# Contiguous q, k, v; all row maxima of a window pair by one instruction; the last sample's x added by VectorE

### Which function is being tuned?

```python
def _conv1x1_relu(x, w, b):
    y = jnp.einsum('oc,bchw->bohw', w, x) + b[None, :, None, None]
    return jax.nn.relu(y)
# h = group norm of x
q = _conv1x1_relu(h, wq, bq).transpose(0, 3, 2, 1)   # b w h c
k = _conv1x1_relu(h, wk, bk).transpose(0, 3, 2, 1)
v = _conv1x1_relu(h, wv, bv).transpose(0, 3, 2, 1)
attn = jnp.einsum('bwhc,bwgc->bwhg', q, k) / sqrt(C)
attn = jax.nn.softmax(attn, axis=-1)
out = jnp.einsum('bwhg,bwgc->bwhc', attn, v).transpose(0, 3, 2, 1)
x = x + _conv1x1_relu(out, wfc, bfc)
```

### What was edited?

q32, q_hi, q_lo, k32, k_hi, k_lo and v32 are laid out as C x PAIR x H, so that one window's rows are contiguous; the instructions that read q, k and v from PSUM read every second element there. The scores of both windows lie in one tensor of two banks, one semaphore tells that all are there, and one VectorE instruction takes the maxima of both. In the last sample VectorE applies bias and ReLU in PSUM and adds to x in place, and the chunks are stored when all are done; the accumulating DMA of that sample is gone.

```diff
@@ -67,18 +67,18 @@
         xn = [sb(f"xn{n}", [C, H, PAIR]) for n in range(2)]
         x_hi = [sb(f"x_hi{n}", [C, H, PAIR], F16) for n in range(2)]
         x_lo = [sb(f"x_lo{n}", [C, H, PAIR], F16) for n in range(2)]
-        q32, k32 = sb("q32", [C, H, PAIR]), sb("k32", [C, H, PAIR])
-        q_hi = [sb(f"q_hi{n}", [C, H, PAIR], F16) for n in range(2)]
-        q_lo = [sb(f"q_lo{n}", [C, H, PAIR], F16) for n in range(2)]
-        k_hi = [sb(f"k_hi{n}", [C, H, PAIR], F16) for n in range(2)]
-        k_lo = [sb(f"k_lo{n}", [C, H, PAIR], F16) for n in range(2)]
-        v32 = [sb(f"v32_{n}", [C, H, PAIR]) for n in range(2)]
+        q32, k32 = sb("q32", [C, PAIR, H]), sb("k32", [C, PAIR, H])
+        q_hi = [sb(f"q_hi{n}", [C, PAIR, H], F16) for n in range(2)]
+        q_lo = [sb(f"q_lo{n}", [C, PAIR, H], F16) for n in range(2)]
+        k_hi = [sb(f"k_hi{n}", [C, PAIR, H], F16) for n in range(2)]
+        k_lo = [sb(f"k_lo{n}", [C, PAIR, H], F16) for n in range(2)]
+        v32 = [sb(f"v32_{n}", [C, PAIR, H]) for n in range(2)]
 
         fv_hi = [sb(f"fv_hi{n}", [128, PAIR * HALVES, C], F16) for n in range(2)]
         fv_lo = [sb(f"fv_lo{n}", [128, PAIR * HALVES, C], F16) for n in range(2)]
         probs = [[sb(f"probs{n}_w{w}", [128, HALVES, H]) for w in range(PAIR)] for n in range(2)]
         pT_hi, pT_lo = (sb(name, [128, PAIR, HALVES, H], F16) for name in ("pT_hi", "pT_lo"))
-        negmax = [sb(f"negmax_w{w}", [128, HALVES]) for w in range(PAIR)]
+        negmax = sb("negmax", [128, PAIR, HALVES])
         sums = [sb(f"sums_w{w}", [128, HALVES]) for w in range(PAIR)]
         rsum = [sb(f"rsum_w{w}", [128, HALVES]) for w in range(PAIR)]
 
@@ -104,9 +104,10 @@
 
         q_ps, k_ps, vf_ps, u_ps = bank("q_ps"), bank("k_ps"), bank("vf_ps"), bank("u_ps")
         q_hw, k_hw, v_hw = (t[:, :].rearrange("c (h w) -> c h w", w=PAIR) for t in (q_ps, k_ps, vf_ps))
+        q_wh, k_wh, v_wh = (t[:, :].rearrange("c (h w) -> c w h", w=PAIR) for t in (q_ps, k_ps, vf_ps))
         u_hw = u_ps[:, :].rearrange("c (w h) -> c h w", w=PAIR)
-        s_ps = [bank(f"s_ps{w}") for w in range(PAIR)]
-
+
+        s_ps = ctx.enter_context(nc.psum_tensor("s_ps", [128, PAIR, HALVES, H], F32))
         t_ps = ctx.enter_context(nc.psum_tensor("t_ps", [128, PAIR, HALVES, H], F32))
 
 
@@ -122,14 +123,13 @@
         q32_done, k32_done, v32_done = sem("q32_done"), sem("k32_done"), sem("v32_done")
         fv_hi_done, fv_lo_done = sem("fv_hi_done"), sem("fv_lo_done")
         q_hi_done, q_lo_done, k_hi_done, k_lo_done = sem("q_hi_done"), sem("q_lo_done"), sem("k_hi_done"), sem("k_lo_done")
-        s_in_psum = [sem(f"s_in_psum_w{w}") for w in range(PAIR)]
-        max_done = [sem(f"max_done_w{w}") for w in range(PAIR)]
+        s_in_psum, max_done = sem("s_in_psum"), sem("max_done")
         exp_done = [sem(f"exp_done_w{w}") for w in range(PAIR)]
         rsum_done = [sem(f"rsum_done_w{w}") for w in range(PAIR)]
         probs_done = [sem(f"probs_done_w{w}") for w in range(PAIR)]
         t_in_psum = sem("t_in_psum")
         pT_hi_done, pT_lo_done = sem("pT_hi_done"), sem("pT_lo_done")
-        u_in_psum, y_done = sem("u_in_psum"), sem("y_done")
+        u_in_psum, relu_done, y_done = sem("u_in_psum"), sem("relu_done"), sem("y_done")
         sample_done, x_added = sem("sample_done"), [sem(f"x_added{c}") for c in range(CHUNKS)]
 
         pieces_done = sem("pieces_done")
@@ -201,10 +201,12 @@
                         sp.wait_ge(x_added[c], (s + 1) * 16)
                         store(s, buf, c)
                         load(s + 2, buf, c)
-            for s in (B - 2, B - 1):
-                for c in range(CHUNKS):
-                    sp.wait_ge(x_added[c], (s + 1) * 16)
-                    store(s, s % 2, c)
+            for c in range(CHUNKS):
+                sp.wait_ge(x_added[c], (B - 1) * 16)
+                store(B - 2, 0, c)
+            sp.wait_ge(y_done, N)
+            for c in range(CHUNKS):
+                store(B - 1, 1, c)
             for c in range(CHUNKS):
                 sp.wait_ge(stored[c], B * 16)
 
@@ -239,11 +241,11 @@
                         wait(pe, exp_done[w], i)
                         for a in range(HALVES):
                             rows = slice(a * 128, (a + 1) * 128)
-                            last = product(s_ps[w][:, a * H:(a + 1) * H],
-                                           [(q_hi[par][:, rows, w], k_hi[par][:, :, w]),
-                                            (q_hi[par][:, rows, w], k_lo[par][:, :, w]),
-                                            (q_lo[par][:, rows, w], k_hi[par][:, :, w])])
-                        last.then_inc(s_in_psum[w], 1)
+                            last = product(s_ps[:, w, a, :],
+                                           [(q_hi[par][:, w, rows], k_hi[par][:, w, :]),
+                                            (q_hi[par][:, w, rows], k_lo[par][:, w, :]),
+                                            (q_lo[par][:, w, rows], k_hi[par][:, w, :])])
+                    last.then_inc(s_in_psum, 1)
                 if live(i + 2):
 
                     wait(pe, x_lo_done, i + 3)
@@ -262,7 +264,7 @@
                         wait(pe, fv_lo_done, i + 1)
                     for t in range(PAIR * HALVES):
                         w, tok = t // HALVES, slice(t % HALVES * 128, (t % HALVES + 1) * 128)
-                        last = nc.tensor.matmul(vf_ps[:, t * C:(t + 1) * C], v32[nxt][:, tok, w], wT[:, 3, :],
+                        last = nc.tensor.matmul(vf_ps[:, t * C:(t + 1) * C], v32[nxt][:, w, tok], wT[:, 3, :],
                                                 start=True, stop=True)
                     last.then_inc(fv_in_psum, 1)
                 if live(i - 1):
@@ -310,12 +312,12 @@
                                          bias=shift[xb][:, :], scale=rstd[xb][:, :]).then_inc(xn_done, 1)
                 if live(i):
                     for w in range(PAIR):
-                        wait(act, max_done[w], i + 1)
+                        wait(act, max_done, i + 1)
                         wait(act, t_in_psum, i - 1)
                         wait(act, rsum_done[w], i)
                         for a in range(HALVES):
-                            last = nc.scalar.activation(probs[par][w][:, a, :], s_ps[w][:, a * H:(a + 1) * H], ACT.Exp,
-                                                        bias=negmax[w][:, a:a + 1], accum_out=sums[w][:, a:a + 1])
+                            last = nc.scalar.activation(probs[par][w][:, a, :], s_ps[:, w, a, :], ACT.Exp,
+                                                        bias=negmax[:, w, a:a + 1], accum_out=sums[w][:, a:a + 1])
                         last.then_inc(exp_done[w], 1)
                 if live(i + 3):
                     wait(act, xn_done, i + 4)
@@ -324,10 +326,10 @@
                 if live(i + 2):
                     wait(act, q_in_psum, i + 3)
                     wait(act, q_lo_done, i + 2)
-                    nc.scalar.activation(q32[:, :, :], q_hw, ACT.Relu, bias=bq_scaled[:, :],
+                    nc.scalar.activation(q32[:, :, :], q_wh, ACT.Relu, bias=bq_scaled[:, :],
                                          scale=SCALE).then_inc(q32_done, 1)
                     wait(act, q32_done, i + 3)
-                    wait(act, s_in_psum[1], i + 1)
+                    wait(act, s_in_psum, i + 1)
                     nc.scalar.activation(q_hi[par][:, :, :], q32[:, :, :], ACT.Copy).then_inc(q_hi_done, 1)
                     wait(act, k32_done, i + 3)
                     nc.scalar.activation(k_hi[par][:, :, :], k32[:, :, :], ACT.Copy).then_inc(k_hi_done, 1)
@@ -406,11 +408,6 @@
             pool.wait_ge(half_done, 1)
             normaliser(0, 0)
             samples(pool, step, sample, N - 1)
-            pool.wait_ge(y_done, N)
-            pool.sem_inc(sample_done, 1)
-            for c in range(CHUNKS):
-                pool.wait_ge(stored[c], (B - 1) * 16)
-                add_x(B - 1, (B - 1) % 2, c)
 
         @block.vector
         def _(dve):
@@ -466,20 +463,26 @@
                     col = (p - 2 + PAIRS if behind else p - 2) * PAIR
                     place = Xhw[1 - buf if behind else buf][:, :, bass.ds(col, PAIR)]
                     wait(dve, u_in_psum, i - 1)
-                    nc.vector.tensor_scalar(place, u_hw, b_raw[:, 3:4], 0.0, ALU.add, ALU.max).then_inc(y_done, 1)
+                    if isinstance(s, int) and (s == B or s == B - 1 and not behind):
+
+                        nc.vector.tensor_scalar(u_ps[:, :], u_ps[:, :], b_raw[:, 3:4], 0.0,
+                                                ALU.add, ALU.max).then_inc(relu_done, 1)
+                        wait(dve, relu_done, i - 1 - (B - 1) * PAIRS)
+                        nc.vector.tensor_tensor(place, place, u_hw, ALU.add).then_inc(y_done, 1)
+                    else:
+                        nc.vector.tensor_scalar(place, u_hw, b_raw[:, 3:4], 0.0, ALU.add, ALU.max).then_inc(y_done, 1)
                 if live(i):
```

(11 more changed lines are left out.)

### Where does the old version spend its time?

The page is one execution under the profiler, slowest core; times in us unless marked ns, Lnnn a source line. Parts: engine busy times, 40 slices in busy tenths (PEclk is TensorE's granted clock), DMA queues, the critical chain, the costliest instruction groups (busy, mean ns, idle before and its releaser), DMA issues.

```text
span 3535.2 us, 80619 instructions
## 1 busy us (share of the span) xinstructions
PE 3377.1 (96%) x25092; PEld 2617.1 (74%) x25092; DVE 3134.7 (89%) x5348; ACT 3232.2 (91%) x7682; POOL 2909.2 (82%) x2726
## 2 busy tenths in 40 slices
PE   5999999999999999999999999999999999999991
PEld 4777777777777777777777777777777777777771
DVE  6998989899898998989999898998989989899881
ACT  5999999999999999999999999999999999999991
POOL 4888898888888888888888888888888888888981
PEclk9999999999999999999999999999999999999996
DMA  4008245090641807236081450806328072360706
GB/s 193 0 0 213 72 106 179 3 249 34 152 133 36 250 0 191 94 77 209 0 226 60 119 167 11 249 26 156 129 47 239 1 191 94 83 202 0 190 0 190
DMA packets 56566, 403.93 MB, mean 114 GB/s; under 512 B 6785, under 2 KB 7297, under 8 KB 7297
## 3 DMA queue, kind: packets, MB, share of 16 engines
q1 hardware_dynamic: 38016, 268.72, 21.4%
q0 software_dynamic: 18432, 134.23, 19.1%
HBM read 268.70 MB, written 134.22 MB: 114 GB/s over the span
## 4 chain that ended last, share of the span: by engine, by line
PE 69%; DMA 18%; DVE 4%; issue 3%; ACT 2%; POOL 1%; SPq 0%; ACTq 0%; POOLq 0%; DVEq 0%
PE u_ps L215 16%; PE s_ps L215 13%; DMA out_x<-x_sample 11%; PE vf_ps L265 10%; PE t_ps L231 9%; DMA x_sample<-in_x 8%; PE vf_ps L215 7%; PE k_ps L215 7%; PE q_ps L215 7%; DVE pieces L419 1%; ACT probs_w L317 1%; DVE fv_lo L472 1%; ACT xn L309 1%; POOL probs_w L378 1%; POOL x_lo L384 0%
## 5 line engine op out<-in xcount | busy, mean ns | idle before, releaser
L378 POOL TENSOR_TENSOR probs_w<-probs_w,rsum_w 128x512 f32<-128x512 f32 x1024 | 1064.7, 1040 | 521.6 <-DVE rsum_w L461 502.6
L317 ACT ACTIVATE probs_w<-s_ps,negmax_w 128x256 f32<-128x256 f32 x2048 | 937.2, 473 | 42.7 <-DVE negmax_w L477 42.7
L477 DVE TENSOR_REDUCE negmax_w<-s_ps 128x2 f32<-128x512 f32 x1024 | 698.1, 691 | 43.2 <-PE s_ps L215 3.6
L299 ACT ACTIVATE pT_hi<-t_ps 128x1024 f16<-128x1024 f32 x512 | 524.2, 1024 | 122.6 <-PE t_ps L231 122.6
L370 POOL TENSOR_TENSOR q_lo<-q,q_hi 128x512 f16<-128x512 f32 x512 | 629.7, 1230 | 3.0 <-ACT q_hi L331 3.0
L373 POOL TENSOR_TENSOR k_lo<-k,k_hi 128x512 f16<-128x512 f32 x512 | 627.2, 1225 | 0.2 <-ACT k_hi L333 0.2
L488 DVE TENSOR_TENSOR pT_lo<-t_ps,pT_hi 128x1024 f16<-128x1024 f32 x512 | 616.7, 1204 | 1.8 <-ACT pT_hi L299 1.8
L265 PEld LDWEIGHTS vf_ps<-wT,v 128*128 128x128 f32 x4096 | 563.7, 197 | 71.7 <-DVE v L482 6.6
L384 POOL TENSOR_TENSOR x_lo<-xn,x_hi 128x512 f16<-128x512 f32 x512 | 596.0, 1164 | 2.1 <-ACT x_hi L323 2.1
L469 DVE TENSOR_SCALAR x_sample<-u_ps,b_raw 128x512 f32<-128x512 f32 (+1 forms) x512 | 381.7, 746 | 217.8 <-PE u_ps L215 203.8
L215 PE MATMUL u_ps<-pT_hi,fv_hi 128*128 128x256 f16 x2048 | 557.1, 272 | 7.8 <-DVE pT_lo L488 6.7
(11 more groups left out here) (61 smaller groups left out, 6439.1 us busy)
## 6 DMA issues: line engine op xcount, KB each, us to landing
x_sample<-in_x SPq DMA_DIRECT2D x128, 1024.0 KB, 6.4
x_sample<-in_x POOLq DMA_DIRECT2D x128, 1024.0 KB, 11.9
out_x<-x_sample SPq DMA_DIRECT2D x128, 1024.0 KB, 8.7
w_raw<-in_L_conv_wq SPq DMA_DIRECT2D x1, 64.0 KB, 4.5
w_raw<-in_L_conv_wk SPq DMA_DIRECT2D x1, 64.0 KB, 4.2
w_raw<-in_L_conv_wv SPq DMA_DIRECT2D x1, 64.0 KB, 4.0
w_raw<-in_L_conv_wfc SPq DMA_DIRECT2D x1, 64.0 KB, 3.7
b_raw<-in_L_conv_bq SPq DMA_DIRECT2D x1, 0.5 KB, 3.4
```

The costliest lines, as they stand in the source:

```text
L299: nc.scalar.activation(pT_hi[:, :, :, :].rearrange("p w b h -> p (w b h)"), t_ps[:, :, :, :].rearrange("p w b h -> p (w b h)"), ACT.Copy). ...
L317: last = nc.scalar.activation(probs[par][w][:, a, :], s_ps[w][:, a * H:(a + 1) * H], ACT.Exp, bias=negmax[w][:, a:a + 1], accum_out=sums[w ...
L378: nc.gpsimd.tensor_tensor(probs[par][w][:, :, :], probs[par][w][:, :, :], rsum[w][:, :].rearrange("p (a o) -> p a o", o=1).to_broadcast([1 ...
L477: nc.vector.tensor_reduce(negmax[w][:, :], s_ps[w][:, :].rearrange("p (a g) -> p a g", g=H), AX.X, ALU.max, negate=True).then_inc(max_done ...
```

### How long did it take before?

| what | before |
|---|---|
| median of 3 runs | 3533.18 us |
| the profiled execution: its own time | 3537.03 us |
| the profiled execution: its span | 3535.2 us |
| busy PE (TensorE products) | 3377.1 us (96%) |
| busy PEld (weight loads, beside PE) | 2617.1 us (74%) |
| busy ACT (ScalarE) | 3232.2 us (91%) |
| busy DVE (VectorE) | 3134.7 us (89%) |
| busy POOL (GpSimd) | 2909.2 us (82%) |
| mean granted TensorE clock | 0.989 |

### What happened to the run time?

Change in run time: +10.6%.

The changed kernel takes 3903.78 us (median of 4 runs, 3901.49 to 3905.56) against 3531.62 us (median of 4 runs) of the kernel before: a ratio of 1.1056, with a 95% interval of 1.1038 to 1.1073. It is slower by a tenth.

What follows compares the result with a forecast made beforehand. TensorE was taken to bound the kernel, with u gated by VectorE's pT_lo almost without slack. Sum: 3533 + 435 (later u) - 25 (scores) - 30 (sample boundaries) - 30 (end) + 10 (addition), about 3890 us, range 3800 to 3960.

Steps and rivals of the forecast that it cites:

- The chain: In each step, VectorE's pT_lo gates u with hardly any slack; the merged reduction starts u 0.85 to 1.0 us later.
- The size of a step's loss: 0.85 to 1.0 us later start of u in each of 512 steps, 435 to 510 us more in all.
- The merged reduction's length: VectorE's one reduction of 1024 elements per partition takes 1.20 us, at most the 1.37 of the two before.
- The f32 weight loads: On TensorE, contiguous v makes loads cheaper (197 ns strided, 141 contiguous), but within waiting time, so no gain was counted.
- the faster side: If the later maxima stay hidden, cheaper weight loads (115 us) and the shorter end (30 us) give about 3390 us; chance 0.08.
- The faster scores: Score products on contiguous operands may save some 25 us, an estimate.
- The end: After the last product, the last sample's DMA additions vanish: half of the 60 us of transfers, so 30 us less.
- VectorE's addition in the last sample: VectorE's extra addition, replacing the accumulating DMA there, gives back about 10 us.
- The waits at the borders of samples: Waits at sample boundaries that exist before the change are partly absorbed, perhaps 30 us less.

### Why was the prediction right?

The forecast was 3890 us (3800 to 3960), the time is 3903.78 us. The main cause is the merged reduction of the row maxima: with the maxima by window again and everything else of the change kept, the kernel took 3502.16 us; with only the maxima merged in the kernel before, 3971.47 us.

- The chain. The forecast said that u (the product that gives the output) is released by VectorE's pT_lo (the low part of the transposed probabilities) with hardly any slack, that the one reduction would wait for the scores of both windows, and that the delay would close into a loop through the transposes and the next scores. So it was: the profiled step grew from 6.55 to 7.43 us, TensorE waited for pT_lo in front of u 512 times, once a step, 333.8 us in total, and the chain of waits runs through maxima, exponentials and pT_lo.
- The size of a step's loss. 0.85 to 1.0 us were forecast before the gain of the faster scores, and the sum used the lower end. The steps measured say 0.88 with that gain in it (0.05 us), 0.93 without. 512 times 0.88 is 451 us, where the sum had 410 (435 less 25).
- The merged reduction's length. 1.20 to 1.37 us were forecast, 1.22 measured, against 2 times 0.69. The instruction itself is cheaper, by 0.16 us a pair; its price is the overlap that it gives up. Two experiments put a number on each half of it: starting the maxima late (two reductions, both behind all scores) costs 167 us, handing them over together (exponentials of both windows behind both maxima) 162 us.
- The f32 weight loads. The forecast took it that contiguous v makes them cheaper, from 197 ns towards the 141 ns of the transposes, and priced half of 8 loads times 56 ns, 0.22 us a step. They measured 191 ns, and since loads overlap, even their duration is not what they cost: the eight products of vf took 0.94 us in the chain before and 0.89 with v contiguous and the maxima by window. It did no harm, because the sum counted nothing for them; but the time named for the faster side, 3390 us, rested on it. With the maxima by window and v contiguous the step was 6.56 us, no shorter than before, since the way over ScalarE's exponentials and pT_lo then holds u.
- The faster scores. About 25 us were forecast, with no row behind them. Beside the merged reduction they bring 26 (1.32 us for the 12 products against 1.37, 512 times). With the maxima by window they bring nothing, for the reason just given.
- The end. 30 us less were forecast for the accumulating DMA that vanishes; it is 41.7. The forecast took half of the last 60 us, but the stores alone also move faster: the last 22 us run at 381 GB/s, against 276 GB/s before.
- VectorE's addition in the last sample was given 10 us. Its steps there take 7.48 us on average (u at 3794.28 and, six steps later, at 3839.15) instead of 7.43, which makes 2 us in 32 steps. With the maxima by window it does cost about 10: the steps there took 6.94 instead of 6.56 us.
- The waits at the borders of samples. From the first product of u to its last pass 3413.5 us before (56.5 to 3470.0) and 3818.4 after (57.1 to 3875.5), 404.9 more. 0.88 us in each of 511 steps would be 450, so about 45 us were absorbed where 30 were forecast.

The mechanism was right, but that the time came within 14 us of the forecast is partly luck. The steps lost about 41 us more than the sum had, and the other terms (end, borders, addition: 50 us less in the sum, about 85 measured) gave some 35 us more back.

The Trainium skill, "VectorE: DVE Perf Modes", section "Rules for kernel authors", advises to minimise the number of VectorE's instructions. The trace agrees as far as busy time goes: the reductions' total fell from 698.1 to 626.8 us. The time of the kernel went the other way, because the saved fixed cost was paid with a later start.

### What carries over to other kernels?

Before two instructions are merged, ask what the first of them was waiting for and who waited for it: a merged instruction starts with its last input and releases with its last output. What counts is the time from the last input to the release, read along the loop that returns to the same instruction, and not the instruction's own length. And when two chains are equally long, as here TensorE's own work and the way over ScalarE's exponentials to VectorE's pT_lo, shortening one is worth nothing, while a delay on the other is paid as soon as its slack is used up.

Ask also which links of the loop are waits for data and which are only program order. In the changed kernel pT_lo's last input ended at 1704.33 us of the step shown, and pT_lo began at 1706.95, because it stands behind a reciprocal that it does not need. Whether moving it ahead of that reciprocal removes the loss was not tried.

### What did the runs show of the hardware?

- The reduction from PSUM took 691 ns for 512 elements a partition and 1224 ns for 1024: 533 ns for 512 more, 0.96 elements a nanosecond, and so about 158 ns fixed. The Trainium skill, "VectorE: DVE Perf Modes", sections "Specifications" and "The perf-mode tier table", gives 0.96 GHz and one element a cycle for this operation; the trace agrees.
- Reading every second f32 element of PSUM cost ScalarE and VectorE nothing: q took 697 ns (702 before), v 742 (750), k 731 (733).
- The f32 weight load of v took 197 ns at every second element and 191 contiguous, so the step between elements is not what sets it apart from the 141 ns of the transposes' loads. What does was not tried. Eight such loads with their products took 0.94 us at every second element and 0.89 contiguous, against 0.87 for eight transposes, so the pace of the products differs far less than the durations of the loads.
- The granted clock of TensorE stayed at 1.00 from 1600 to 1810 us of the run (the level of 2.4 GHz) although it waited 0.65 us in each step of 7.43 us; over the span it was 0.997.
